# An adaLN attention and mixture-of-experts layer: the arrays needed first are packed into one input tensor, with three fewer filler matmuls ahead of the first transposes

## What was changed

One input tensor `first` of 6144 floats (24 KB) per partition replaces `x_tok`, `mod_first`, `mod_rest` and the first two heads. Its row for a partition holds x (4 KB), the first modulation weights (4 KB), heads 0 and 1 (4 KB each) and the rest of the modulation weights (8 KB), in this order. The loads have the same targets, sizes, order and semaphores; only their source addresses are others. The first group of matmuls of ones has 13 in place of 16.

```diff
+FIRST_X, FIRST_MOD, FIRST_HEADS, FIRST_REST = 0, NB * QT * D, NB * QT * D + 4 * KT * P, NB * QT * D + 4 * KT * P + 2 * CHUNK
+FIRST_SIZE = FIRST_REST + KT * 4 * D
...
                 if n == 0:
-                    sp.dma_start(raw[0][:, 0:QK], heads[0, :, 0:QK]).then_inc(first_qk_loaded, 16)
+                    sp.dma_start(raw[0][:, 0:QK], first[:, FIRST_HEADS:FIRST_HEADS + QK]).then_inc(first_qk_loaded, 16)
                     sp.wait_ge(x_loaded[1], 16)
-                    sp.dma_start(raw[0][:, QK:CHUNK], heads[0, :, QK:CHUNK]).then_inc(raw_loaded[0], 16)
+                    sp.dma_start(raw[0][:, QK:CHUNK], first[:, FIRST_HEADS + QK:FIRST_HEADS + CHUNK]).then_inc(raw_loaded[0], 16)
                     return
-                sp.dma_start(raw[SLOT[n]][:], (heads if kind == "head" else ffn)[c]).then_inc(raw_loaded[SLOT[n]], 16)
+                if n == 1:
+                    source = first[:, FIRST_HEADS + CHUNK:FIRST_REST]
+                else:
+                    source = heads[c - 2] if kind == "head" else ffn[c]
+                sp.dma_start(raw[SLOT[n]][:], source).then_inc(raw_loaded[SLOT[n]], 16)
...
-                sp.dma_start(x_sb[:, rows, :], x_tok[:, rows, :]).then_inc(x_loaded[t], 16)
-            sp.dma_start(w_first[:], mod_first).then_inc(mod_first_loaded, 16)
+                source = first[:, FIRST_X + t * QT * D:FIRST_X + (t + 1) * QT * D].rearrange("p (t d) -> p t d", d=D)
+                sp.dma_start(x_sb[:, rows, :], source).then_inc(x_loaded[t], 16)
+            source = first[:, FIRST_MOD:FIRST_HEADS].rearrange("p (h k m) -> p h k m", h=KT, k=KT)
+            sp.dma_start(w_first[:], source).then_inc(mod_first_loaded, 16)
             load_chunk(0)
             load_chunk(1)
-            sp.dma_start(w_rest[:], mod_rest).then_inc(mod_rest_loaded, 16)
+            sp.dma_start(w_rest[:], first[:, FIRST_REST:FIRST_SIZE].rearrange("p (k m) -> p k m", k=KT)).then_inc(mod_rest_loaded, 16)
...
-            warm_up(16)
+            warm_up(13)
...
+    shapes = dict(first=[P, FIRST_SIZE], x_chan=[P, KT, TOK], c_chan=[P, KT, NB], heads=[HEADS - 2, P, CHUNK],
+                  ffn=[FFN_CHUNKS, P, CHUNK], router_w=[P, KT, EXPERTS])
...
+            first=np.concatenate([tiles(own).reshape(P, -1)] + first_weights, axis=1),
```

More of the change, by code:

```diff
@@ L192, in sb, with layer_kernel @@
         return t
-def layer_kernel(nc, x_tok, x_chan, c_chan, mod_first, mod_rest, heads, ffn, router_w, out):
+def layer_kernel(nc, first, x_chan, c_chan, heads, ffn, router_w, out):
     with ExitStack() as ctx:
@@ L1685, in build_program @@
 def build_program(nc):
-    shapes = dict(x_tok=[P, NB * QT, D], x_chan=[P, KT, TOK], c_chan=[P, KT, NB], mod_first=[P, KT, KT, 2 * P],
-                  mod_rest=[P, KT, 4 * D], heads=[HEADS, P, CHUNK], ffn=[FFN_CHUNKS, P, CHUNK], router_w=[P, KT, EXPERTS])
+    shapes = dict(first=[P, FIRST_SIZE], x_chan=[P, KT, TOK], c_chan=[P, KT, NB], heads=[HEADS - 2, P, CHUNK],
+                  ffn=[FFN_CHUNKS, P, CHUNK], router_w=[P, KT, EXPERTS])
     ins = {name: nc.dram_tensor(name, shape, F32, kind="ExternalInput").ap() for name, shape in shapes.items()}
@@ L1718 @@
     ffn = np.concatenate([low, up, down], axis=0)
-    shared = dict(
-        heads=heads, ffn=ffn, router_w=tiles(np.asarray(L0_ffn_Wg).T),
-        mod_first=tiles(wmod[:, 0:2 * D]).reshape(P, KT, 2, KT, P)[:, :, :, ::-1].transpose(0, 3, 1, 2, 4).reshape(P, KT, KT, 2 * P),
-        mod_rest=tiles(wmod[:, 2 * D:]),
-    )
+    shared = dict(heads=heads[2:], ffn=ffn, router_w=tiles(np.asarray(L0_ffn_Wg).T))
+    mod_first = tiles(wmod[:, 0:2 * D]).reshape(P, KT, 2, KT, P)[:, :, :, ::-1].transpose(0, 3, 1, 2, 4)
+    first_weights = [mod_first.reshape(P, -1), heads[0], heads[1], tiles(wmod[:, 2 * D:]).reshape(P, -1)]
     shared = {name: np.ascontiguousarray(a) for name, a in shared.items()}
@@ L1730 @@
             shared,
-            x_tok=np.ascontiguousarray(tiles(own)),
+            first=np.concatenate([tiles(own).reshape(P, -1)] + first_weights, axis=1),
             x_chan=np.ascontiguousarray(tiles(own.T)),
```

## The program it belongs to

```python
mod = (silu(c) @ wmod).reshape(B, 6, 1, -1)             # c [16, 256], wmod [256, 1536]
sa, ca, ga, sb, cb, gb = (mod[:, i] for i in range(6))
h = layernorm(x) * (1 + ca) + sa                        # x [16, 256, 256]
x = x + ga * attention(h, w_qkv, w_o)                   # 16 heads of 128; values = probs @ v
h = layernorm(x) * (1 + cb) + sb
return x + gb * ffn(h, Wg, W1, W2, W3, A1, B1, A2, B2, A3, B3)   # top 2 of 8 low-rank experts on a shared base
```

## The kernel as it stood

| | us |
|---|---|
| runs | 245.78, 276.06, 245.34; median 245.78 |
| the profiled execution, its own time | 245.5 |
| its span, first to last instruction | 243.7 (the cores: 242.1 to 243.7) |
| TensorE busy | 236.4 of the span (97%), 1932 matmuls |
| VectorE, ScalarE, GpSimd busy | 174.4, 148.0, 141.1 |
| DMA | 5930 packets, 18.17 MB, mean 75 GB/s |

### Its profile

How to read it: one execution, slowest core, us unless ns; L and a number is a source line. 1 busy time by engine, 2 the same in 40 slices (tenths; PEclk the granted TensorE clock), 3 DMA queues, 4 the chain that set the end, 5 groups by cost and what they waited for, 6 DMA issues and landing times.

```text
span 243.7 us, 5351 instructions; the slowest of 8 cores (242.1 to 243.7 us)
## 1 busy us (share of the span) xinstructions
PE 236.4 (97%) x1932; PEld 231.1 (95%) x1932; DVE 174.4 (72%) x387; ACT 148.0 (61%) x396; POOL 141.1 (58%) x153
## 2 busy tenths in 40 slices
PE   7999999999989999999999999999999999999994
PEld 7899999999979999999999999999999999999993
DVE  3656789899778678787987985999766774333393
ACT  2187888888986786776577767644555323233330
POOL 3155698888885564543536529798967844333320
PEclk9999999999999999999999999999999999999999
DMA  6996534655254000220200000233200001000001
GB/s 145 301 307 223 147 101 151 185 156 186 69 134 151 3 1 3 86 83 7 86 3 0 1 3 3 73 101 89 86 3 0 3 0 44 3 0 5 0 0 43
DMA packets 5930, 18.17 MB, mean 75 GB/s; under 512 B 912, under 2 KB 1552, under 8 KB 5776
## 3 DMA queue, kind: packets, MB, share of 16 engines
q1 hardware_dynamic: 5616, 17.77, 24.2%
q10 hardware_dynamic: 288, 0.07, 0.1%
HBM read 17.31 MB, written 0.52 MB: 73 GB/s over the span
## 4 chain that ended last, share of the span: by engine, by line
PE 67%; DVE 16%; ACT 6%; issue 4%; DMA 4%; SPq 1%; DVEq 0%; ACTq 0%
PE ps_o L145 5%; PE ps_s L145 5%; PE ps_s L147 5%; PE ps_s L146 5%; PE ps_o L146 5%; PE ps_o L147 4%; DMA raw_chunk<-heads 4%; DVE pair L1224 4%; PE ps_k L145 4%; PE ps_k L147 3%; PE ps_k L146 3%; PE ps_q L145 3%; PE ps_q L146 3%; PE ps_q L147 3%; DVE wsum L1246 3%
## 5 line engine op out<-in xcount | busy, mean ns | idle before, releaser
L1570 POOL TENSOR_TENSOR wsum_lo<-wsum,wsum_hi 128x256 fp32r<-128x256 f32 (+1 forms) x24 | 22.2, 926 | 34.2 <-ACT wsum_hi L990 34.2
L1231 DVE TENSOR_REDUCE small<-ps_s 128x2 f32<-128x512 f32 x32 | 21.9, 687 | 10.8 <-PE ps_s L147 10.6
L1561 POOL TENSOR_TENSOR qk_lo<-raw_chunk,qk_hi 128x512 fp32r<-128x512 f32 x16 | 20.7, 1291 | 11.2 <-ACT qk_hi L950 11.2
L990 ACT CAST wsum_hi<-wsum 128x256 fp32r<-128x256 f32 (+1 forms) x24 | 11.5, 478 | 21.8 <-DVE wsum L1246 21.7
L1606 POOL TENSOR_TENSOR first_weighted<-glu,weightT 128x256 f32<-128x256 f32 x14 | 10.7, 764 | 23.5 <-DVE glu L1360 23.5
L973 ACT ACTIVATE probs<-ps_s,small 128x256 f32<-128x256 f32 x48 | 22.6, 476 | 2.4 <-DVE small L1231 2.3
L1561 POOL TENSOR_TENSOR vo_lo<-raw_chunk,vo_hi 128x512 fp32r<-128x512 f32 x16 | 20.7, 1294 | 4.2 <-ACT vo_hi L950 4.2
L1561 POOL TENSOR_TENSOR late_lo<-raw_chunk,late_hi 128x512 fp32r<-128x512 f32 x14 | 19.3, 1392 | 1.0 <-DVE chosen_by_rank L1325 1.0
L145 PE MATMUL ps_s<-pair 128*128 128x256 f32 x64 | 18.3, 286 | 0.8 <-DVE wsum L1246 0.8
L145 PE MATMUL ps_o<-values_lo,vo_hi 128*128 128x256 f32 x64 | 18.2, 284 | 0.0
L146 PE MATMUL ps_s<-pair 128*128 128x256 f32 x64 | 17.8, 278 | 0.0
(11 more groups left out here) (343 smaller groups left out, 1019.7 us busy)
## 6 DMA issues: line engine op xcount, KB each, us to landing
raw_chunk<-heads SPq DMA_DIRECT2D x15, 512.0 KB, 4.9
raw_chunk<-ffn SPq DMA_DIRECT2D x12, 512.0 KB, 4.0
mod_rest_sb<-mod_rest SPq DMA_DIRECT2D x1, 1024.0 KB, 10.5
x_sb<-x_tok SPq DMA_DIRECT2D x2, 256.0 KB, 3.3
mod_first_sb<-mod_first SPq DMA_DIRECT2D x1, 512.0 KB, 7.1
raw_chunk<-heads SPq DMA_DIRECT2D x2, 256.0 KB, 8.2
x2T<-x_chan SPq DMA_DIRECT2D x1, 512.0 KB, 5.7
yT<-y_out SPq DMA_DIRECT2D x3, 128.0 KB, 2.4
```

Of the source, the lines that this page charges most:

```text
L990: nc.scalar.copy(wsum_hi[:, columns(i)], flat[:, columns(i)]).then_inc(wsum_hi_ready, 1)
L1231: nc.vector.tensor_reduce(negmax[:, j * QT:(j + 1) * QT], score_bank(i, j)[:].rearrange("p (q s) -> p q s", q=QT), AX.X, ALU.max, negate=T ...
L1561: nc.gpsimd.tensor_tensor(lo, source, hi.bitcast(F32), ALU.subtract).then_inc(w_lo_ready, 1)
L1570: nc.gpsimd.tensor_tensor(wsum_lo[:, columns(i)], flat[:, columns(i)], wsum_hi[:, columns(i)].bitcast(F32), ALU.subtract).then_inc(wsum_lo ...
```

## On the chip

New time over old: 1.0113, so slower.

| | before | after |
|---|---|---|
| median | 245.78 us | 248.23 us |
| lowest | 245.26 us | 247.49 us |
| ratio, 95% interval | | 1.0113 [1.0068, 1.0159] |
| profiled execution, its own time and span | 245.5, 243.7 us | 249.11, 247.3 us |

The kernel became 1.1% slower, within 2% and clear of noise.

A forecast was written before the change was run, and what follows sets the result against it. TensorE, 97% busy from 12 us, was taken as the bound, its start set by head 0's transfer. Between a gain of 0 and about 1.1 us it took 0.6 us off 245.5 to 245.8 us: 245.0 us, range 243.6 to 246.5.

The forecast's parts named there:

- the end moves by what the start of the head 0 projection moves: TensorE from 12 us on: nearly always busy, so the projection's start, set by head 0's transfer and split, moves the end.
- A busy share of 97%: TensorE from 12 us on: busy for 97% of the span, the ground for tying the end to the projection's start.
- the projection would start 0.6 us earlier: Start of the head 0 projection, 11.93 us: 0.6 us taken, between no gain and about 1.1 us.
- the 1.1 us that earlier landings could give: Modulation and head 0 weights: if both land 1.1 us or more earlier, the projection starts about 1.1 us earlier.
- The 1.2 us counted for the three missing fillers: TensorE ahead of the transposes: 13 filler matmuls in place of 16 take out 3/16 of 6.54 us, 1.2 us.
- the shorter fill alone changes nothing: Start of the kernel: transposes end sooner, but modulation waits for its weights and the projection for head 0; gain 0.
- the slow stretch around 5 us: Loads at 115 GB/s against 385 around 9 us; part may come from many separate tensors touched first, or from the start.
- The way to the other side: Loads: rows 24 KB apart read more slowly than packed ones, head 0 lands 1.2 us later, idle before modulation; 246.8 us.

## Review

### Why the prediction was wrong

Predicted were 245.0 us, a small gain, with a range up to 246.5; measured were 248.23 us.

- **That the end moves by what the start of the head 0 projection moves, with the later stages keeping their lengths: this step failed.** On core 1, the slowest, the projection started at 11.37 us against 11.38 us before, and the span grew from 243.6 to 247.3 us: the start stood still and the end moved by 3.7 us. A second transfer, that of the rest of the modulation weights (1 MB), is needed 5 us behind the start. Before, it landed at 15.7 us on this core and was used at 16.3 us. A busy share of 97% doesn't show that TensorE is fed with so little to spare. With the 24 KB rows it landed at 19.5 us; TensorE stood still for 3.05 us, and then ran at the lower clock, which cost 1.7 us more.
- **That the projection would start 0.6 us earlier, about half of the 1.1 us that earlier landings could give: this gain did not come either.** Over the eight cores it started at 11.3 us on average, against 11.1 us before; core by core the shift was between 0.7 us earlier and 0.8 us later. Nor did the landing of head 0 set that start in general: before, only cores 0 and 5 waited for its split (0.4 and 0.2 us). The first modulation weights landed 6.8 us after their issue on average, against 6.7 us. The 1.2 us counted for the three missing fillers, as 3/16 of all their time, were too much as well: the matmuls of ones took 0.6 us less on average (5.5 against 6.1 us).
- **That the shorter fill alone changes nothing.** The runs agree as far as they can: with 13 fillers and separate tensors the ratio was 1.0015 [0.9960, 1.0071], with no matmul waiting for the rest of the modulation weights in the trace; one of its six executions took 247.84 us with one core at a clock of 0.986, and why is open. The packed tensor with 16 fillers was as slow as with 13, 1.0104 [1.0045, 1.0162] of the time before against 1.0113 [1.0068, 1.0159].
- **That joining separate tensors may fill up the slow stretch around 5 us.** With the arrays joined but each dense, the time stayed (1.0007 [0.9981, 1.0033]).
- **The way to the other side** named slower reads of rows 24 KB apart, and they are the main cause. Its size was wrong, 1.2 us with a time of 246.8 us, because it was worked out for the landing of head 0 and not for the transfer with the least slack, left out the clock, and reckoned with one core's numbers, where the unluckiest of eight sets the time. The range ended at 246.5 us, below even the time that this way gave.

The main cause of the measured outcome is the distance of 24 KB between the rows of the packed tensor. Between 8.5 and 12.5 us the cores read 323 to 380 GB/s before, and 206 to 270 GB/s on five of eight after, with DMA engines busy for 92% and more of the time in both. Five separate tensors with 24 KB rows read 184 to 271 GB/s and made seven cores wait; the packed tensor with 28 KB rows read 313 to 335 GB/s and took 244.47 us, 0.9973 [0.9963, 0.9982] of the time before. The same arrays in one tensor, each dense, read 309 to 378 GB/s and took 1.0007 [0.9981, 1.0033] of the time before. So the padding gave back the whole loss and a little more, for 4 KB per row that nobody reads. The clocks say the same: in each of 15 executions of the four kernels with 24 KB rows at least one core had a mean clock of 0.993 or less, and in none of 19 of the kernel before, 7 with dense rows and 9 with 28 KB rows did any core fall below 0.997. The Trainium skill, page "DMA: Bandwidth & Descriptors", section "Latency and other measured facts", reports the same kind of loss for copies between HBM tensors at far greater distances, powers of two from 512 KiB up, and advises: "Pad the row pitch by a few KiB". The remedy agrees with the runs here; 24 KB is neither large nor a power of two. Its reason, streams that fall on the same memory channels, is called an inference there and isn't settled by these runs either.

The price of the wait has two parts. On core 1 the clock was granted in full up to 21 us and fell to 0.5, 1.2 GHz, behind the gap; it was back at full speed by 25 us. The 3.05 us of waiting, the 1.7 us of lower clock and a projection that started 0.6 us later (11.37 against 10.79 us) are 5.35 us; core 1 took 5.1 us longer than core 2 of the same execution, which neither waited nor lost clock. Core 5 waited 0.7 us and kept its clock, core 0 waited 0.9 us and lost it. The Trainium skill, page "TensorE: Matmul & The Clock Gate", section "The HAM clock gate", has these two levels and idleness as the reason for the lower one. The two levels are there in the traces, and on core 1 the fall came behind a gap; in the run described next it also came with no wait longer than 0.6 us in the ten us before.

That a late transfer costs only through this wait is shown in part: when TensorE used the weights 5 us later, the core with the latest weights (18.4 us) took 243.3 us, but on five cores the clock fell at another place, which may be that edit's own doing, and the kernel still took 1.0054 [1.0033, 1.0075] of the time before.

### What to carry to other kernels

Ahead of a change to loads, list for each transfer when it lands and when it is first used; the one with the least slack decides, and a busy engine doesn't show it. When arrays are packed so that each partition's row grows, the distance between rows is a parameter of its own: time it with a few KB of padding before the packing is judged. With eight cores, look at every core's span and clock, since the time is that of the unluckiest one.

### What the runs showed of the hardware

- Between 8.5 and 12.5 us, 23 of the 32 cores traced with rows 24 KB apart (four kernels, loads of 2 to 8 KB per partition) read at 184 to 290 GB/s and the other nine at 295 to 350 GB/s; with rows 28 KB apart all eight read at 313 to 335 GB/s. The same core is slow in one kernel with 24 KB rows and undisturbed in the next.
- The clock fell on some cores and not on others with nearly the same work: after the edit that moved the first use of the weights, cores 4 and 6 ran the same matmuls within 0.3 us of each other up to 21 us, then core 4 kept 1.00 and core 6 had 0.84 from 20.5 to 24.5 us and 0.74 from 24.5 to 28.5 us.
- The packed tensor with 28 KB rows let the projection of head 0 begin between 10.4 and 10.9 us on all cores, against 10.7 to 11.9 us before. With the shorter fill alone it began between 10.3 and 11.4 us, and with dense rows in one tensor between 10.4 and 11.4 us, so part of it may be the shorter fill.
